# Token weights of the FFN layers by DMA instead of TensorE, and a regrouped score block in the second attention

**Trace summary.** How to read it: one execution, slowest core, us unless ns; L and a number is a source line. 1 busy time by engine, 2 the same in 40 slices (tenths; PEclk the granted TensorE clock), 3 DMA queues, 4 the chain that set the end, 5 groups by cost and what they waited for, 6 DMA issues and landing times.

```text
span 700.9 us, 16596 instructions; the slowest of 8 cores (696.7 to 700.9 us)
## 1 busy us (share of the span) xinstructions
PE 654.1 (93%) x5493; PEld 596.0 (85%) x5493; DVE 438.9 (63%) x1029; ACT 341.4 (49%) x872; POOL 141.2 (20%) x168
## 2 busy tenths in 40 slices
PE   8799988999999999888998999989998899989997
PEld 6799888989998877688997866788998788879997
DVE  1677658888684555568988267568887547971001
ACT  2723228355462434356665256456766457633331
POOL 0113100014431000002224000003333336650111
PEclk9999999999999999999999999999999989999999
DMA  8614352743321133353241450113443110105720
GB/s 244 201 62 166 119 201 89 221 151 119 136 70 35 40 141 122 125 176 121 69 144 61 139 162 2 61 61 121 155 129 115 62 60 1 62 1 182 269 93 9
DMA packets 12738, 78.76 MB, mean 112 GB/s; under 512 B 1392, under 2 KB 1776, under 8 KB 4976
## 3 DMA queue, kind: packets, MB, share of 16 engines
q1 hardware_dynamic: 12656, 77.70, 33.0%
HBM read 77.56 MB, written 0.13 MB: 111 GB/s over the span
## 4 chain that ended last, share of the span: by engine, by line
PE 76%; DVE 8%; issue 7%; ACT 6%; POOL 1%; DMA 1%; ACTq 0%; DVEq 0%; POOLq 0%; SPq 0%
PE ps L270 31%; PE ps L1145 4%; PE ps L742 4%; PE ps L189 4%; PE ps L403 2%; PE ps L1856 2%; PE ps L1305 2%; PE ps L442 1%; PE ps L1512 1%; PE ps L1306 1%; PE ps L1490 1%; PE ps L1325 1%; DVE hb L2003 1%; PE ps L1294 1%; PE ps L277 1%
## 5 line engine op out<-in xcount | busy, mean ns | idle before, releaser
L189 PE MATMUL ps<-consts 128*128 128x128 f32 x424 | 59.6, 281 | 1.2 <-DVE HT L1426 1.2
L189 PEld LDWEIGHTS ps<-consts 128*128 128x128 f32 x424 | 52.7, 193 | 8.6 <-issue 8.3
L1070 POOL TENSOR_TENSOR f2prod<-f2prod,f2cwb 128x258 f32<-128x258 f32 x32 | 27.5, 858 | 136.0 <-ACT f2cwb L1012 135.1
L1258 POOL TENSOR_TENSOR HT<-HT,f0scaled 128x516 f32<-128x516 f32 x9 | 28.8, 3201 | 105.2 <-DVE f0scaled L1216 105.0
L1070 POOL TENSOR_TENSOR f1prod<-f1prod,f1cwb 128x516 f32<-128x516 f32 x16 | 21.6, 1355 | 139.2 <-ACT f1cwb L1012 139.1
L2003 DVE TENSOR_TENSOR_SCAN hb<-dA,h,ps 128x256 f32<-128x256 f32 x64 | 42.5, 723 | 8.6 <-PE ps L1866 5.0
L1180 ACT ACTIVATE f0raw<-ps 128x516 f32<-128x516 f32 x36 | 22.1, 613 | 44.2 <-PE ps L270 42.2
L1185 ACT ACTIVATE f3hid<-ps,vecs 128x130 f32<-128x130 f32 x64 | 20.2, 366 | 34.0 <-PE ps L742 33.5
L1856 PE MATMUL ps<-dg,dt 128*128 128x256 f32 x128 | 35.0, 398 | 0.9 <-DVE hb L2003 0.9
L1214 DVE SCALAR_TENSOR_TENSOR f3scaled<-ps,vecs,f3cwb 128x130 f32<-128x130 f32 x16 | 4.8, 348 | 44.6 <-ACT f3cwb L1168 44.6
L1936 ACT ACTIVATE dA<-d,a3c 128x256 f32<-128x256 f32 x64 | 28.3, 500 | 8.1 <-DVE hb L2003 7.5
(11 more groups left out here) (606 smaller groups left out, 2305.6 us busy)
## 6 DMA issues: line engine op xcount, KB each, us to landing
ring<-in_w_f_up SPq DMA_DIRECT2D x33, 1024.0 KB, 4.8
ring<-in_w_f_dn SPq DMA_DIRECT2D x25, 1024.0 KB, 4.8
ring<-in_w_a SPq DMA_DIRECT2D x8, 706.0 KB, 17.2
ring<-in_w_a SPq DMA_DIRECT2D x8, 577.5 KB, 4.4
ring<-in_w_a SPq DMA_DIRECT2D x4, 384.0 KB, 3.3
ring<-in_w_a_in SPq DMA_DIRECT2D x1, 1024.0 KB, 6.0
ring<-in_w_a_delta SPq DMA_DIRECT2D x1, 1024.0 KB, 8.0
consts<-in_consts SPq DMA_DIRECT2D x1, 813.0 KB, 8.4
```

The lines of the kernel that those rows point to most:

```text
L189: pe.matmul(ps[:, bank, 0:P], x, x, start=True, stop=True)
L1070: pool.tensor_tensor(q, q, over(self.cwb[v % 2], f.groups), ALU.mult).then_inc(self.sem("raws"), 1)
L1258: pool.tensor_tensor(self.h[:, :, 0:w], self.h[:, :, 0:w], self.scaled[u % 2], ALU.add).then_inc(self.sem("added"), 1)
```

**Timings so far.**

| | before |
|---|---|
| time, median of 3 runs | 704.2 us |
| the profiled execution | 702.42 us, its span on the slowest core 700.9 us |
| PE busy | 654.1 us (93%) |
| DVE / ACT / POOL busy | 438.9 / 341.4 / 141.2 us |
| share of the chain that ended last | PE 76%, DVE 8%, issue 7%, ACT 6% |
| DMA | 78.76 MB, mean 112 GB/s |

**Computes.**

```python
# FFN of layer 0 (8 routed experts + 1 shared); layers 1 to 3 have the same form
cw = top-k weight of each token for each expert          # (tokens, experts)
total = silu(x @ w1_shared) @ w2_shared
for e in range(8):
    total += cw[:, e:e+1] * (silu(x @ w1[e]) @ w2[e])
# layer 1: 16 gated experts, y += ((silu(x@W1+b1) * (x@W3+b3)) @ W2 + b2) * we
# layer 2: 32 gated experts and a 33rd weight, out = x * zero_w + sum of we * y
# layer 3: 8 experts, the one with the largest logit
# attention of layer 1, 16 heads of 64
scores = einsum('bqhd,bkhd->bhqk', q, k)
scores = where(triu(ones, k=1), -inf, scores)
attn = softmax(scores, axis=-2)      # over the queries
```

**Patch.**

- The rows of token weights are no longer spread by TensorE and copied by ScalarE. The turned weights are written to a DRAM tensor (`rows_out`) and read back with every partition given a copy of each row (`rows_in`), in one to three chunks for each layer, both issued from ScalarE's queue.
- In the gated layers the lag goes from 4 to 6 and from 8 to 11; the matmul banks of the hidden layer are three pairs instead of two (the third one is that of the spread rows); in a step the rounding of the scaled product (high half on ScalarE, low half on VectorE) comes ahead of the expert's activation and product.
- The 33rd row of f2 is applied after expert 24 instead of after the last one. In f0 and f3 the last addition is VectorE's instead of GpSimd's.
- In the second attention the two heads of a pair alternate, each on 64 rows of TensorE, and the causal mask is added by two 64-row matmuls for each head and key block instead of one of 128 rows. VectorE waits for both heads before its maxima.
- Some matmuls that only keep the clock up are left out along with the spread.

```diff
-FFNS = [Ffn("f0", 9, 8, False, 8, 9, 2, T, 1, 0, 1, 1), Ffn("f1", 16, 2, True, 16, 16, 4, T, 3, 4, 2, 4),
-        Ffn("f2", 32, 1, True, 40, 33, 6, T, 5, 8, 4, 8), Ffn("f3", 8, 8, False, 8, 8, 1, OWN, 1, 0, 1, 1)]
+FFNS = [Ffn("f0", 9, 8, False, 8, 9, 2, T, 1, 0, 1, 1), Ffn("f1", 16, 2, True, 16, 16, 4, T, 3, 6, 2, 4),
+        Ffn("f2", 32, 1, True, 40, 33, 6, T, 5, 11, 4, 8), Ffn("f3", 8, 8, False, 8, 8, 1, OWN, 1, 0, 1, 1)]
...
-            def spread_out(self, pe, u, bank):
-
-                pick = identr[:, u:u + 1].broadcast_to([P, P])
-                piece = self.f.piece
-                for i in range(self.f.halves):
-                    out = ps[:, bank + i, self.f.spread:self.f.spread + self.f.piece]
-                    pe.matmul(out, pick, cwt_hi[:, i * piece:(i + 1) * piece], start=True, stop=False)
-                    mm = pe.matmul(out, pick, cwt_lo[:, i * piece:(i + 1) * piece], start=False, stop=True)
-                return mm
-
-            def spread_view(self, bank):
-                f = self.f
-                return ps[:, bank:bank + f.halves, f.spread:f.spread + f.width // f.halves]
+            def rows_out(self, act):
+
+                self.wait(act, "cwt", 1)
+                act.dma_start(self.cw_dram, self.cwt).then_inc(self.sem("rows_out"), 16)
+
+            def rows_in(self, act):
+
+                self.wait(act, "rows_out", 16)
+                for i, (a, b, tile) in enumerate(self.chunks):
+                    act.dma_start(tile, self.cw_dram[a:b, :].unsqueeze(0).broadcast_to([P, b - a, self.f.width])).then_inc(self.sem(f"rows{i}"), 16)
+
+            def weight_row(self, eng, u):
+
+                for i, (a, b, tile) in enumerate(self.chunks):
+                    if a <= u < b:
+                        self.wait(eng, f"rows{i}", 16)
+                        return tile[:, u - a, :]
...
+                cut = f.rows // 2
+                early = al.take(f"{p}rowsa", cut, w)
                 assert al.at <= floor
                 self.hid = [[ar.take(f"{p}hid{s}{x}", f.groups, w, dtype=fr) for x in ("hi", "lo")] for s in range(3)]
...
-                self.cwb = [ar.take(f"{p}cwb{s}", w) for s in range(2)]
-                if p == "f1":
-                    self.cwt = ar.take(f"{p}cwt", w, rows=f.rows)
+                late = ar.take(f"{p}rowsb", f.rows - cut, w)
+                first = 2
+                self.chunks = [(0, first, early[:, 0:first, :]), (first, cut, early[:, first:cut, :]), (cut, f.rows, late)]
 
             def bank(self, G, i):
-                return ps[:, 2 * (G % 2) + i, 0:self.f.width]
+                return ps[:, (0, 2, 6)[G % 3] + i, 0:self.f.width]
 
             def steps_range(self):
                 return range(self.f.units + self.f.lag + 3)
+
+            @property
+            def turn_at(self):
+                return {"f1": (4, 0), "f2": (6, 0)}[self.p]
+
+            @property
+            def out_at(self):
+                return {"f1": (4, 1), "f2": (6, 0)}[self.p]
+
+            @property
+            def in_at(self):
+                return {"f1": (6, 1), "f2": (9, 0)}[self.p]
...
-                    v, o = s - f.lag, s - f.lag - 3
-                    if v == 0:
-                        self.turn(pe)
+                    o = s - f.lag - 3
                     for g in range(f.groups):
                         G = s * f.groups + g
                         if s < f.units:
-                            self.wait(pe, "sig", G - 1)
-                            self.wait(pe, "raw", G - 1)
+                            self.wait(pe, "sig", G - 2)
+                            self.wait(pe, "raw", G - 2)
                             self.hidden(pe, s, g).then_inc(self.sem("hps"), 1)
-                        if g == 0 and 0 <= v < f.rows:
-                            if v == 0:
-                                keep_clock(pe, 6)
-                            self.wait(pe, "cwt", 2)
-                            self.wait(pe, "cwb", v - 1)
-                            self.spread_out(pe, v, 6 + v % 2).then_inc(self.sem("spread"), 1)
+                        if (s, g) == self.turn_at:
+                            self.turn(pe)
...
+                        if g == 0 and 0 <= l < f.units:
+                            self.wait(act, "raws", l + 1)
+                            self.wait(act, "out", l - 2)
+                            act.copy(self.hid[l % 3][0], self.prod[l % len(self.prod)]).then_inc(self.sem("hi"), 1)
...
+                        if (s, g) == self.out_at:
+                            self.rows_out(act)
+                        if (s, g) == self.in_at:
+                            self.rows_in(act)
                         if g:
                             continue
-                        if 0 <= v < f.rows:
-                            self.wait(act, "spread", v + 1)
-                            self.wait(act, "raws", v - 1)
-                            act.copy(self.cwb[v % 2], ps[:, 6 + v % 2, 0:w]).then_inc(self.sem("cwb"), 1)
                         if 0 <= v < f.units:
                             self.high_dn(act, v, 0)
-                        if 0 <= l < f.units:
-                            self.wait(act, "raws", l + 1)
-                            self.wait(act, "out", l - 2)
-                            act.copy(self.hid[l % 3][0], self.prod[l % len(self.prod)]).then_inc(self.sem("hi"), 1)
...
+                        if (s, g) == self.turn_at:
+                            for _ in route:
+                                pass
+                        if g == 0 and 0 <= l < f.units:
+                            self.wait(dve, "hi", l + 1)
+                            hi, lo = self.hid[l % 3]
+                            dve.tensor_tensor(lo, self.prod[l % len(self.prod)], hi.bitcast(f32), ALU.subtract).then_inc(self.sem("hid"), 1)
...
-                for v in range(f.rows):
-                    self.wait(pool, "cwb", v + 1)
-                    if v < f.units:
-                        self.wait(pool, "raw", f.groups * (v + 1))
-                        q = self.prod[v % len(self.prod)]
-                        pool.tensor_tensor(q, q, over(self.cwb[v % 2], f.groups), ALU.mult).then_inc(self.sem("raws"), 1)
-                    else:
-                        pool.tensor_tensor(XC[:, :, :], XN[:, :, :], over(self.cwb[v % 2], C), ALU.mult).then_inc(self.sem("zero"), 1)
+                for v in range(f.units):
+                    cwb = self.weight_row(pool, v)
+                    self.wait(pool, "raw", f.groups * (v + 1))
+                    q = self.prod[v % len(self.prod)]
+                    pool.tensor_tensor(q, q, over(cwb, f.groups), ALU.mult).then_inc(self.sem("raws"), 1)
+                    if self.p == "f2" and v == 24:
+                        pool.tensor_tensor(XC[:, :, :], XN[:, :, :], over(self.weight_row(pool, f.units), C), ALU.mult).then_inc(self.sem("zero"), 1)
                         self.wait(pool, "zero", 1)
                         pool.tensor_tensor(HT[:, :, :], HT[:, :, :], XC[:, :, :], ALU.add).then_inc(self.sem("zero"), 1)
 
...
+                if p == "f0":
+                    self.chunks = [(0, 2, SQ[:, :, :]), (2, 4, XC[:, :, :]), (4, f.rows, ar.take(f"{p}rows", f.rows - 4, w))]
+                else:
+                    self.chunks = [(0, f.rows, ar.take(f"{p}rows", f.rows, w))]
...
-                        keep_clock(pe, 6 if f.split else 3, bank=f.route_bank)
-                        self.wait(pe, "cwt", 2)
-                        self.spread_out(pe, 0, self.out_bank(0))
+                        self.wait(pe, "cwt", 1)
                     self.wait(pe, "taken", u - 1)
-                    if u:
-                        self.spread_out(pe, u, bank)
                     if not f.split:
                         loaded(pe, "f3_dn", u)
                     for d in range(C):
+                        if u == 0 and d == 1:
+                            self.turn(pe)
                         for m in range(f.mt):
...
-                def weights(u):
-
-                    self.wait(act, "out", max(u, 1) + 1)
-                    self.wait(act, "taken", u - 1)
-                    act.copy(self.cwb[u % 2].rearrange("p (i t) -> p i t", i=f.halves), self.spread_view(self.out_bank(u))).then_inc(self.sem("cwb"), 1)
-
...
+                        if (u, g) == (1, f.groups - 1):
+                            self.rows_out(act)
+                        if (u, g) == (2, 0):
+                            self.rows_in(act)
                 if f.split:
                     ready_table(act, ACT.Ln)
-                weights(f.units - 2)
-                weights(f.units - 1)
+                    self.wait(act, "out", f.units - 1)
...
-                    self.wait(dve, "cwb", u + 1)
                     self.wait(dve, "added", u - 1)
                     b = self.out_bank(u)
-                    o, x, k = self.scaled[u % 2], ps[:, b:b + C, 0:w], self.cwb[u % 2]
```

(64 more changed lines are left out.)

4 lines of the change are left out of this document (removed).

**Effect.** Faster: a run takes 2.9% less time than it did.

The changed kernel takes 684.5 us (median of 4 runs) against 704.15 us before. The ratio is 0.9705, 95% interval 0.9666 to 0.9744: faster by about 3%. Executions in which one die ran at a lower clock are left out of every ratio, which leaves three of the changed kernel, with a median of 683.3 us, and of experiments 6 and 7 the profiled execution alone, so that these two are judged by their stages.

The account below looks back on a forecast made before the run. The prediction took TensorE to bound the kernel where the change acts. 704 - 26 (FFNs) - 10 (attention) + 6 (rows' transfers) = 674 us, put at 676 for VectorE's waits; 8 in 10 between 664 and 690.

Parts of the forecast that it names:

- the attention's gain: Second attention: alternating halves with both heads at once save 1.3 us for each of 8 pairs, 10 us.
- the cost of the rows' transfers: All FFNs: the second chunk may come late and ScalarE waits for the turned rows before its writes; 6 us lost.
- The block of scores and mask of a pair of heads: Second attention: the scores of a pair may fall from 3.03 to about 1.2 us.
- took 4 us off again: Second attention: both heads' maxima start at the end, their chain ends after TensorE's other work; 1.3 us counted per pair.
- two reasons for a shorter block: Second attention: less mask and switching between 64 and 128 rows, and both heads at once; 3.03 to about 1.2 us.
- The FFNs' own gain of 26 us: f0 to f3: spreading matmuls removed, a wait in f2 reduced and ends shortened, together 26 us before the rows' cost.
- 18 us for the 150 spreading matmuls: f0, f1, f2, f3: removed matmuls at 0.12 us at most save 4, 4, 8 and 2 us, nearly all on the path.
- 3 us for a wait of TensorE on VectorE in f2: f2's middle: later lag and earlier rounding should remove a 0.97 us wait, but half stays as VectorE limits; 3 us.
- 5 us for shorter ends: f2's end loses GpSimd's 33rd-row work, 2 us; last additions of f0 and f3 and weight copies leave the tails, 3 us.
- The forecast said that the DMA share of 0.41 left room: f2: 33 rows to 128 partitions are 4.4 MB and fit, yet the second chunk may come late; within the 6 us.
- the next limit of f2's middle: f2: VectorE, busy 41.70 of 47 us, becomes the next limit, so half of the wait stays; 3 us gained.
- The way to a slower kernel that the forecast named: Each FFN: rows land late and stall the pipeline, TensorE's clock falls further; 712 us, chance of slower 0.04.

Follow-up runs that it names:

- experiments 6 and 7: Changed kernel, rows read from an input without waiting for the write, in f1 and f2 at step 1; 7 has VectorE wait there, not GpSimd: 671.0 and 659.8 us.

**Why the prediction was right in its sum and wrong in its terms.**

The forecast was 676 us in a range of 664 to 690; the kernel took 684.5 us. The direction was right and the time is inside the range, but two terms were mis-sized, the attention's gain by 6 us and the cost of the rows' transfers by 16 us. They partly cancelled, and that was luck: with the attention's gain as forecast and the transfers as measured the time would have been near 690 us, the end of the range.

- **Main cause of the gain: the second attention, 15.8 us (73.9 to 58.1), forecast as 10.** With this part alone the kernel took 684.8 us, ratio 0.9718 against 0.9705 for the whole. The block of scores and mask of a pair of heads fell from 3.03 to 1.26 us, forecast as 1.2; eight of them are 14.2 us. The forecast then took 4 us off again, since the maxima of both heads start later. Most of that wait did not come: a pair's period fell from 7.5 to 5.8 us, nearly as much as the block, and TensorE's waits for VectorE in the pairs and after the last one were 2.3 us against 1.2 before, each on the slowest core. The clock gave something that the forecast had put at nothing. Before, the granted clock was 0.81 in two stretches of 9 us of this stage, and a pair in them took 9.1 us instead of 7.5, 3.2 us together; after, it was 1.00 all through. Blocks and clock make 17.4 us, so 1.6 us were lost again. What had lowered the clock before is not shown: TensorE was busy in nearly all of the time ahead of it (24.84 of 25 us).
- **What makes the block short.** With only the mask cut into 64-row matmuls the block took 1.97 us, with only the heads alternating 1.71 us, with both 1.26 us. The forecast gave two reasons for a shorter block, fewer changes between matmuls on 64 and on 128 rows and two heads at once, and both are shown. Page "TensorEngine Tiling (Array Packing)" of the Trainium skill, section "Key Properties", says that a change of tiling mode drains TensorE and that different tiles may load and multiply in parallel; the runs agree, with 1.06 us for each block without the seven changes and 0.71 us more from overlap. These shares depend on the order, as alternating the heads also removes four of the seven changes.
- **The FFNs' own gain of 26 us came out right in size, not in all its parts.** In a timing run whose rows are read early from an input (so that they hold other numbers than the weights), with nobody in f1 and f2 held up by the write, the four FFNs took 358.8 us against 385.2 before, 26.4 us less. The forecast's parts were 18 us for the 150 spreading matmuls, 3 us for a wait of TensorE on VectorE in f2 and 5 us for shorter ends. No run takes these apart. It put the matmuls that only kept the clock up at nothing, though 4.7 us of them had stood on the chain of waits and are gone. And it read a step of f2 as 18 matmuls and then a wait of 0.97 us. That is the length of VectorE's operation; TensorE itself stood still for it 0.21 to 0.24 us every other step, 5.6 us in all of f2, and with the rows early still 5.0 us.
- **The step that failed: "I take 6 us" for rows that come late and for ScalarE's waits.** It cost 21.7 us (380.5 with the change less 358.8 in that timing run): f0 6.7, f1 4.8, f2 10.2. Even this is rather too little, as with GpSimd issuing the transfers f0 was shorter by another 2.9 us (median of the cores). The forecast saw ScalarE waiting for the turned rows before the write, but not that it waits, in order, for the write to land before it may issue the reads. In f0 this write of 9.1 KB took 5.13 us under the weight loads (277 GB/s), TensorE idled for 4.83 us and then ran at half clock for 4.8 us. With the same transfers issued by GpSimd, which had nothing else to do then, f0 took 117.4 us on four cores and 119.0 to 123.8 on the others, instead of 128, and the kernel 675.6 us.
- **In f2 the late landing cost most.** The forecast said that the DMA share of 0.41 left room, and that the second chunk might come late. On the mean there was room, but the 4.3 MB were asked for at once, three to five steps before they were used: the first chunk, of two rows, took 5.4 us to land and the second, of 1.8 MB, 13.3 us. Moving them to GpSimd's queue left f2 at 96.1 us. Reading them at the same step without a wait for the write took it from 95.5 to 93.3 us, and reading them eight steps sooner, with nobody waiting for the write, to 85.3 us.
- The forecast put VectorE as the next limit of f2's middle. With the rows early, VectorE was busy all of a stretch of 20 us there, and TensorE did 170 matmuls in it, 0.118 us each, no slower than the 0.122 us of f0 before: in this stretch the two are level and VectorE costs nothing. The 5.0 us come where the first output is due and towards the end of the layer.
- The way to a slower kernel that the forecast named, late rows and a lower clock, is what happened in f0 and f2. It was not enough against the attention's gain, and in the attention the clock rose.

In the forecast's terms: 704 - 15.8 - 26.4 + 21.7 = 683.5 us, against 684.5. The last two terms are by their making the 4.7 us that the four FFNs gained; only their split rests on the timing run.

One thing stays open: how much of the 21.7 us is idling and how much the lowered clock was not measured apart. In f2 of the slowest core the mean granted clock was 0.93, against 1.00 before. An estimate from it is at most 7 us for the clock there (0.07 of 96.9 us), less what fell into idle time.

**What to carry to other kernels.**

A small transfer that takes work off the busiest engine is not free because it is small: count its time to land under the load of that moment, and ask which engine stands still for it. Issue it, and the transfer that depends on it, from a queue whose engine has nothing else to do (here it won 10 us in f0 on half of the cores, nothing in f2, and cost up to 5 us in f3), and ask for large reads as soon as their source is ready, not a step before their use. Where matmuls of half the array's rows alternate with full ones, cut the full ones in half too, and let the halves take turns.

**What the runs showed of the hardware that was not expected.**

- The same 33.3 KB write took 6.75 us ahead of the reads, with weight loads beside it, and 17.03 us when it was issued behind 4.3 MB of reads in the same queue of ScalarE.
- Issued from GpSimd's queue, the write took 4.8 to 6.2 us in f2 (33.3 KB), 1.7 to 4.0 us in f1 (16.1 KB), 5.2 to 6.8 us in f0 (9.1 KB) and 3.1 to 4.1 us in f3 (4.1 KB), over the eight cores: its size does not order these times. Page "DMA: Bandwidth & Descriptors" of the Trainium skill, section "Anatomy of one DMA — SWDGE (gpsimd) path", puts the fixed cost of a DMA on GpSimd's path at about 2 us. Only f1's write comes near that in these traces.
- TensorE's clock was at half (0.50 over 4.8 us) directly after 4.83 us of idling in f0, and rose again while TensorE ran without a pause (0.91 over the next 5 us). An estimate of what this took beyond the idling itself is 2.4 us, half of the 4.8.
- The kernel after has a wider spread over the cores (669.6 to 679.0 us) than the attention's part alone (678.0 to 683.1 us). The landing time of the same 1.8 MB chunk in f2 differs from core to core, and f2 follows it: from 11.0 us to land and 93.6 us for f2 up to 14.0 and 97.0.
